# One layer of causal attention and a factored FFN on 8 cores: the last tile takes a path of its own, and V products come in larger groups

## The chip, the cores and the metric

One Trainium2 chip, the same program on its 8 cores, each with its own two of 16 sequences; nothing is exchanged between cores. The metric is the device time of the slowest core in microseconds (us). Engines are named as in the profile: PE is TensorE, PEld its weight loads, DVE VectorE, ACT ScalarE, POOL GpSimd, SP SyncE, which issues most DMAs.

## The reference

Input x is [16, 2048, 1024] in f32. One layer is computed:

```
h = layernorm(x)
q, k, v = h@Wq+bq, h@Wk+bk, h@Wv+bv        # 16 heads of q, 4 of k and v, 64 wide
q, k = rotary(q), rotary(k)
a = softmax(causal(q k^T / 8)) v           # each k/v head serves 4 q heads
x = x + layernorm(a@Wo + bo)
W_real, W_imag = unfold(G1_R,G2_R), unfold(G1_I,G2_I)      # 512 x 512 each
r, i = split(layernorm(x))
f = concat(r@W_real.T - i@W_imag.T + b_r, r@W_imag.T + i@W_real.T + b_i)
x = x + layernorm(f)
```

## The kernel before, in words

A core works through 32 tiles of 128 rows (g = 0 to 31, 16 for each sequence; i = g % 16). For each tile: statistics of x and a normalised bf16 copy xb (POOL); its transpose xt; three products of 512 columns (qkv, 8 contraction steps each); rotation (DVE `rot`, POOL `rotp`); transposes of q and k; scores, exponentials, V products, `rec` and `norm` on DVE into ctxs; its transpose ctxt ("ctd"); two products with Wo (halves nb = 0, 1); bias added (`we`, L1041), layernorm statistics (`st2`, L887; then aggregate and epsilon on DVE, power on POOL), x1 on DVE (L1067); statistics again; x1b (POOL, L1334); its transpose x1t ("x1d"); two FFN products; copied out of PSUM to fo (`fe`, L1094), statistics `st4`, power `r4` (L1289), `x2` on DVE (L1119), the shifts `m4` on POOL (L1314, L1320), `y` on POOL (L1327), stored by SP (L1410). The tile sizes make the dense work of every tile the same, while attention grows with i.

Attention of a tile is cut into units: (g, H, idx, blk), H one of two groups of 8 q heads, blk a block of 128 keys, the diagonal one first; i + 1 blocks for each H, 544 units in all. A unit is one score event "s" (L822: two matmuls of 64 rows side by side, b = 0, 1, into two PSUM banks; there are two such pairs of banks, so at most two units lie between TensorE and ScalarE) and one exponential on ACT (L1170, 128x1024) into the buffer esb. The V products run by phases: phase j = 2H + b takes the exponentials of one b over all blocks, so its length is i + 1 products; a product "av" is four matmuls of 65 columns (L843). Exponentials of b = 0 lie in a ring of EA_SLOTS, those of b = 1, which are read a phase later, in one of EB_SLOTS.

TensorE works in two modes: scores and paired dense steps ("d", two different jobs on rows 0 to 63 and 64 to 127) use half the rows each, V products, transposes and full dense steps ("f") all 128. A stretch in the second mode is a visit below.

The order of every engine's work is fixed by `plan()` (L83 to L516) before the kernel is built: a small simulation with a cost for each operation (PE_AV 35 ns a matmul, PE_SWITCH 105 ns a change of mode, 1014 ns an exponential) that picks, at each point of its time, the ready event of the best priority. For DVE, ACT, POOL and SP these priorities are in the table `side`: engine, priority, occupancy, duration, list, inputs. For TensorE they are in the loop `while clock["PE"] <= t` (L359 on): in half-row mode a score comes first, if its banks are free and the ring has room (`can_s`); then a change of mode if a transpose waits, if at least AV_GROUP products are ready, or if some are and the ring is full (`room`); then a pair of dense steps. In full mode: transposes, then V products, until none is ready, or a score is possible and 3 x AV_GROUP are done. Among dense jobs `next_job` takes the lowest g + offset (q, w, f in `kn`). `look` and `early` decide how long a single dense job waits for a partner. The engines then carry out these lists with semaphore waits; `unmet` leaves out a wait that is already implied.

The transposes of tiles from the third on are DMA transposes on SP (`ctd` L1395, `x1d` L1405 among them); x, q and k of the first tiles are turned by TensorE with an identity matrix and copied out of PSUM by DVE (`xp`/`xc`, `kp`/`kc`, `qp`/`qc`; L778, L786, L795, L924 to L933).

## Time and profile before

| | us |
|---|---|
| median of 3 runs | 906.72 (906.62 to 950.24) |
| profiled execution | 907.1 |
| its span, slowest core (core 4) | 905.6 |
| spans of the 8 cores | 896.8 to 905.6 |
| busy: PE / ACT / DVE / POOL | 789.8 / 622.0 / 586.5 / 529.3 |

The profiled execution is one run; the span goes from the first to the last instruction of a core. PE's busy time counts matmuls from their start to a modelled end, so it overstates how full TensorE is. The first 60 us load and prepare weights, the last 42 finish the last tile.

### The profile page before, as it was taken

Reading aid. Unit: us, or ns where it says so; the run is one execution under the profiler, and the core shown is the slowest. Engines: PE = TensorE matmul, PEld = TensorE weight load, DVE = VectorE, ACT = ScalarE, POOL = GpSimd, SP = SyncE. Lnnn points to the kernel's source line nnn. Section 1 sums busy time; section 2 is a strip of 40 time slices with the busy share of each in tenths; the row PEclk is TensorE's granted clock in tenths of the full one; section 3 lists DMA queues with packets and bytes.
Section 4 is the critical chain, followed back from the end, with each engine's and each line's share of the span. In section 5 each row is a group of like instructions: output and inputs, shape, how many; then the busy total and the mean of one; then the engine's idle time right before and its main releaser. Section 6 shows DMA issues by size and latency. Waiting matters only on the chain.

```text
span 905.6 us, 26928 instructions; the slowest of 8 cores (896.8 to 905.6 us)
## 1 busy us (share of the span) xinstructions
PE 789.8 (87%) x9050; PEld 419.6 (46%) x9050; DVE 586.5 (65%) x1351; ACT 622.0 (69%) x681; POOL 529.3 (58%) x753
## 2 busy tenths in 40 slices
PE   2499889999999999988999698999999999898842
PEld 2144435434554555554554344544555455454421
DVE  6778777787674765645578778786865675452241
ACT  2026549248997899899875245877988999898900
POOL 5487675688573656355376748868755564432222
PEclk9799899999999999999999899999999999797875
DMA  9954444345332533123235525435424343121011
GB/s 162 199 94 58 95 99 104 90 100 121 74 85 63 108 87 95 50 52 89 51 74 125 102 81 112 99 97 112 108 53 95 74 98 63 37 37 48 13 36 35
DMA packets 153141, 76.37 MB, mean 84 GB/s; under 512 B 140016, under 2 KB 143248, under 8 KB 153008
## 3 DMA queue, kind: packets, MB, share of 16 engines
q1 hardware_dynamic: 148272, 68.44, 33.5%
q0 software_dynamic: 4736, 6.21, 4.6%
q8 instruction: 76, 1.25, 0.6%
q14 instruction: 57, 0.47, 0.2%
HBM read 29.33 MB, written 16.78 MB: 51 GB/s over the span
## 4 chain that ended last, share of the span: by engine, by line
PE 54%; issue 12%; POOL 10%; DVE 8%; DMA 8%; ACT 6%; DVEq 0%; POOLq 0%; SPq 0%; ACTq 0%
PE dn_ps L736 31%; PE dn_ps L843 11%; PE s_ps L822 10%; POOL rot L1244 4%; ACT e_s L1170 4%; DMA ctxt<-ctxs 2%; DMA wqkv_s<-wqkv 2%; DMA x1t<-x1b 2%; DVE st L887 1%; DVE pb L978 1%; ACT sqs L1152 1%; PE s_ps L736 1%; DVE x1f L1067 1%; PE dn_ps L805 1%; POOL rs L1314 1%
## 5 line engine op out<-in xcount | busy, mean ns | idle before, releaser
L1170 ACT ACTIVATE e_s<-s_ps,cbias 128x1024 bf16<-128x1024 f32 x544 | 567.2, 1114 | 115.8 <-PE s_ps L822 110.2
L736 PE MATMUL dn_ps<-wqkv_s,xt_s 64*128 64x512 bf16 (+1 forms) x1324 | 263.9, 385 | 16.2 <-DVE wqkv_s L903 12.8
L822 PE MATMUL s_ps<-qt_s,kt_s 64*128 64x512 bf16 x1088 | 218.9, 394 | 11.6 <-ACT e_s L1170 10.5
L736 PE MATMUL dn_ps<-wffn_s,x1t 64*128 64x512 bf16 (+1 forms) x974 | 193.4, 398 | 17.9 <-DMA x1t<-x1b 16.8
L843 PEld LDWEIGHTS dn_ps<-v_s,e_s 128*128 128x128 bf16 x4244 | 152.7, 98 | 107.4 <-issue 104.5
L736 PE MATMUL dn_ps<-wo_s,ctxt 64*128 64x512 bf16 (+1 forms) x933 | 191.3, 400 | 9.1 <-DMA ctxt<-ctxs 8.7
L843 PE MATMUL dn_ps<-v_s,e_s 128*128 128x65 bf16 x4244 | 185.2, 196 | 15.5 <-ACT e_s L1170 10.2
L736 PEld LDWEIGHTS dn_ps<-wqkv_s,xt_s 64*128 64x128 bf16 (+1 forms) x1324 | 94.6, 96 | 88.4 <-issue 37.7
L1252 POOL TENSOR_SCALAR_AFFINE_SELECT e_s<-e_s 128x512 bf16<-128x512 bf16 x128 | 80.4, 652 | 58.4 <-ACT e_s L1170 58.2
L1244 POOL TENSOR_TENSOR rot<-pa,pb 128x256 bf16<-128x256 f32 (+1 forms) x96 | 73.2, 762 | 63.8 <-DVE pb L978 63.1
L1152 ACT ACTIVATE sqs<-rot 128x1024 bf16<-128x1024 bf16 x32 | 33.7, 1054 | 108.3 <-POOL rot L1244 108.2
L822 PEld LDWEIGHTS s_ps<-qt_s,kt_s 64*128 64x128 bf16 x1088 | 61.7, 94 | 94.0 <-issue 75.4
L736 PEld LDWEIGHTS dn_ps<-wffn_s,x1t 64*128 64x128 bf16 (+1 forms) x974 | 72.0, 98 | 68.4 <-issue 35.3
L736 PEld LDWEIGHTS dn_ps<-wo_s,ctxt 64*128 64x128 bf16 (+1 forms) x933 | 71.8, 99 | 59.7 <-issue 28.3
L1094 DVE COPY fo<-dn_ps 128x512 f32<-128x512 f32 x63 | 42.3, 685 | 76.2 <-PE dn_ps L736 75.9
L887 DVE BATCH_NORM_STATS2 st<-x1f 128x6 f32<-128x512 f32 x128 | 85.1, 683 | 2.8
L1041 DVE TENSOR_TENSOR x1f<-dn_ps,bob 128x512 f32<-128x512 f32 x61 | 41.2, 687 | 58.5 <-PE dn_ps L736 58.1
L1244 POOL TENSOR_TENSOR rot<-pb,pa 128x256 bf16<-128x256 f32 (+1 forms) x96 | 74.4, 775 | 0.0
L976 DVE TENSOR_TENSOR pa<-dn_ps,cos_s 128x512 f32<-128x512 f32 (+1 forms) x91 | 53.8, 592 | 19.4 <-PE dn_ps L736 18.4
L1289 POOL TENSOR_TENSOR rs<-ve,power 128x1 f32<-128x1 f32 x32 | 17.6, 550 | 71.2 <-DVE ve L890 71.2
L1067 DVE SCALAR_TENSOR_TENSOR x1f<-x1f,rs,xf 128x1024 f32<-128x1024 f32 x32 | 42.3, 1323 | 22.2 <-POOL rs L1275 22.0
L1119 DVE SCALAR_TENSOR_TENSOR x1f<-fo,rs,x1f 128x1024 f32<-128x1024 f32 x32 | 43.4, 1356 | 16.3 <-POOL rs L1289 16.1
(89 smaller groups left out, 761.9 us busy)
## 6 DMA issues: line engine op xcount, KB each, us to landing
...
ctxt<-ctxs SPq DMA_TRANSPOSE x32, 3.2
x1t<-x1b SPq DMA_TRANSPOSE x32, 3.1
kt_s<-rot SPq DMA_TRANSPOSE x30, 2.5
```

Of the source, the lines that this page charges most:

```text
L736: mm = t.matmul(f32_of(job), src, w[rows, m * width + nb * 512:m * width + (nb + 1) * 512], start=start, stop=stop, tile_position=(at, 0))
L822: mm = t.matmul(ps[:, o + 512 * b:o + 512 * b + 512], ktv[rows, H, kv_slot(g, blk)], qt[g % QT_BUFS][rows, 4 * H * 128:(4 * H + 4) * 128], ...
L843: mm = t.matmul(ps[:, o + h * 65:o + (h + 1) * 65], esb[:, es + h * 128:es + (h + 1) * 128], vsb[:, at:at + 65], start=(idx == 0 and h == ...
L887: v.bn_stats(out=dst[:, 6 * nb:6 * nb + 6], in_=src[:, 512 * nb:512 * nb + 512]).then_inc(out_sem, 1)
L976: v.tensor_tensor(out=bass.AP(pa[q % 3], 0, [[512, 128], [64, w], [2, 32], [1, 2]]), in0=src, in1=bass.AP(cost, i * 32, [[512, 128], [0, w ...
L1067: v.scalar_tensor_tensor(out=x1f[g % X1_BUFS][:], in0=x1f[g % X1_BUFS][:], scalar=rs2[g % 2][:, 0:1], in1=xf[g % X_BUFS][:], op0=ALU.mult, ...
L1094: v.tensor_copy(out=fo[:, 512 * nb:512 * nb + 512], in_=f32_of(("ffn", g, nb))).then_inc(v_fe, 1)
L1119: v.scalar_tensor_tensor(out=x1f[g % X1_BUFS][:], in0=fo[:], scalar=rs4[g % 2][:, 0:1], in1=x1f[g % X1_BUFS][:], op0=ALU.mult, op1=ALU.add ...
L1152: a.activation(out=sqs[:], in_=rot[g % 2][:, 0:1024], func=AF.Square, accum_out=qkp[g % 2][:, 0:1]).then_inc(a_sq, 1)
L1170: a.activation(out=bass.AP(esb, ea, [[E_WIDTH, 128], [eb - ea, 2], [1, 512]]), in_=bass.AP(ps, o, [[2048, 128], [512, 2], [1, 512]]), func ...
L1244: op = p.tensor_tensor(out=out, in0=in0, in1=in1, op=ALU.subtract)
L1252: p.affine_select(out=esb[:, es:es + 512], in_=esb[:, es:es + 512], pattern=[[0, 4], [1, 128]], compare_op=ALU.is_ge, fill=zero, base=0, c ...
```

## The change

Constants, knobs and the last tile's place in the planner's table (`most` leaves it out of the DMA transposes, of y on POOL and of its store):

```diff
-EA_SLOTS = 8
+EA_SLOTS = 12
-AV_GROUP = 4
+AV_GROUP = 8
+LAST = NTILES - 1
+MERGE = 500
+WARM = (4, 3, 34, 3)
-    kn = dict(look=500, early=1, full=1, q=0.0, w=1.6, f=2.8)
+    kn = dict(look=300, early=3, full=1, q=0.0, w=1.8, f=2.6)
+    most = tiles[:LAST]
-        "fe": ("DVE", 1, 600, 690, halves, lambda g, nb: (("ffn", g, nb), old("x2", g - 1))),
+        "fe": ("DVE", 1, 600, 690, halves[:2 * LAST], lambda g, nb: (("ffn", g, nb), old("x2", g - 1))),
-        "st4": ("DVE", 3, 610, 690, halves, lambda g, nb: (("fe", g, nb), old("ag4", g - 1))),
+        "st4": ("DVE", 3, 610, 690, halves, lambda g, nb: (("fe" if g < LAST else "ffn", g, nb), old("ag4", g - 1))),
-        "y": ("POOL", 4, 1090, 1117, tiles, lambda g: (("x2", g), ("m4", g))),
+        "y": ("POOL", 4, 1090, 1117, most, lambda g: (("x2", g), ("m4", g))),
-        "ctd": ("SP", 0, 1200, DMA_TR, tiles, lambda g: (("norm", g, 3), old("wo", g - 2, 1))),
-        "x1d": ("SP", 0, 1200, DMA_TR, tiles, lambda g: (("x1b", g), ("fsub", 3), old("ffn", g - 2, 1))),
+        "ctd": ("SP", 0, 1200, DMA_TR, most, lambda g: (("norm", g, 3), old("wo", g - 2, 1))),
+        "x1d": ("SP", 0, 1200, DMA_TR, most, lambda g: (("x1b", g), ("fsub", 3), old("ffn", g - 2, 1))),
...
-        "yo": ("SP", 2, 420, 3500, tiles, lambda g: (("y", g),)),
+        "cc": ("DVE", 0, 600, 690, tiles[LAST:], lambda g: (("cp", g), ("wo", g - 2, 1))),
+        "x1c": ("DVE", 0, 600, 690, tiles[LAST:], lambda g: (("x1p", g), ("ffn", g - 2, 1))),
+        "yo": ("SP", 2, 420, 3500, most, lambda g: (("y", g),)),
```

The order on TensorE: transposes of the last tile's ctx and x1 ("cp", "x1p"), idle matmuls ("warm", their number from WARM), a rule for the time after the last V product (`tail`: full dense steps, one job after the other), and a V product's wait for exponentials merged with those of the products behind it that have been ready for MERGE ns:

```diff
+            tail = a_next == n_avs and not parked and lane[64] is None and (lane[0] is None or not lane[0][64])
...
             if mode == 64:
                 if can_s:
                     act = "s"
                 elif tr or n_av >= AV_GROUP or (n_av and not room):
+                    act = "switch"
+                elif tail and (fresh or lane[0] is not None):
...
                 elif can_s:
                     act = "switch"
+                elif tail:
+                    act = "f" if fresh or lane[0] is not None else None
...
+                if tr[0] in ("cp", "x1p") and WARM[0]:
+                    order["PE"].append(("warm", WARM[1 if tr[0] == "cp" else 3]))
...
-                order["PE"].append(("av", a_next))
+                if group == 0 or u >= known:
+                    known = max(u, max((AVS[a_next + k][4] for k in range(n_av)
+                                        if done["e", AVS[a_next + k][4]] <= t - MERGE), default=u)) + 1
+                order["PE"].append(("av", a_next, known))
...
+                if a_next == n_avs and WARM[0]:
+                    order["PE"].append(("warm", WARM[0]))
...
+                if ended and w["job"] == ("wo", LAST, 1) and w["job"] in done and WARM[0]:
+                    order["PE"].append(("warm", WARM[2]))
...
+    order["ACT"] += [("y", LAST, nb) for nb in range(2)]
+    order["SP"] += [("yo", LAST, nb) for nb in range(2)]
```

The instructions:

```diff
+                elif name == "cp":
+                    g = ev[1]
+                    if unmet(v_norm, 4 * (g + 1)):
+                        t.wait_ge(v_norm, 4 * (g + 1))
+                    wait_bank(ev)
+                    for c in range(8):
+                        mm = t.transpose(bf16_of(ev, c * 128, (c + 1) * 128), ctxs[g % 2][:, c * 128:(c + 1) * 128], eyeb[:])
+                    mm.then_inc(p_cp, 1)
+                elif name == "x1p":
+                    g = ev[1]
+                    if unmet(g_x1b, g + 1):
+                        t.wait_ge(g_x1b, g + 1)
+                    wait_bank(ev)
+                    for c in range(8):
+                        mm = t.transpose(bf16_of(ev, c * 128, (c + 1) * 128), x1b[g % 2][:, c * 128:(c + 1) * 128], eyeb[:])
+                    mm.then_inc(p_x1p, 1)
+                elif name == "warm":
+                    if unmet(a_e, len(UNITS)):
+                        t.wait_ge(a_e, len(UNITS))
+                    for _ in range(ev[1]):
+                        t.matmul(s_ps[:, 0:512], eyeb[:], wo[:, 0:512], start=True, stop=True)
...
-                    if unmet(a_e, u + 1):
-                        t.wait_ge(a_e, u + 1)
                     if idx == 0:
                         if unmet(g_mask, 4 * g + j + 1):
                             t.wait_ge(g_mask, 4 * g + j + 1)
+                    if unmet(a_e, ev[2]):
+                        t.wait_ge(a_e, ev[2])
+                    if idx == 0:
...
+                elif name == "cc":
+                    if unmet(p_cp, 1):
+                        v.wait_ge(p_cp, 1)
+                    if unmet(p_wo[0], g - 1):
+                        v.wait_ge(p_wo[0], g - 1)
+                    if unmet(p_wo[1], g - 1):
+                        v.wait_ge(p_wo[1], g - 1)
+                    v.tensor_copy(out=ctxt[:, side_of(g)], in_=bf16_of(("cp", g))).then_inc(v_cc, 1)
...
                 elif name == "st4":
                     nb = ev[2]
-                    if unmet(v_fe, 2 * g + nb + 1):
-                        v.wait_ge(v_fe, 2 * g + nb + 1)
                     if unmet(v_mv4, g):
                         v.wait_ge(v_mv4, g)
-                    stats(st4, fo, nb, v_st4)
+                    if g == LAST:
+                        if unmet(p_ffn[nb], g + 1):
+                            v.wait_ge(p_ffn[nb], g + 1)
+                        v.bn_stats(out=st4[:, 6 * nb:6 * nb + 6], in_=f32_of(("ffn", g, nb))).then_inc(v_st4, 1)
+                    else:
+                        if unmet(v_fe, 2 * g + nb + 1):
+                            v.wait_ge(v_fe, 2 * g + nb + 1)
+                        stats(st4, fo, nb, v_st4)
...
-                    v.scalar_tensor_tensor(out=x1f[g % X1_BUFS][:], in0=fo[:], scalar=rs4[g % 2][:, 0:1],
-                                           in1=x1f[g % X1_BUFS][:], op0=ALU.mult, op1=ALU.add).then_inc(v_x2, 1)
+                    if g == LAST:
+                        for nb in range(2):
+                            cs = slice(512 * nb, 512 * nb + 512)
+                            v.scalar_tensor_tensor(out=x1f[g % X1_BUFS][:, cs], in0=f32_of(("ffn", g, nb)),
+                                                   scalar=rs4[g % 2][:, 0:1], in1=x1f[g % X1_BUFS][:, cs],
+                                                   op0=ALU.mult, op1=ALU.add).then_inc(v_x2, 1)
+                    else:
+                        v.scalar_tensor_tensor(out=x1f[g % X1_BUFS][:], in0=fo[:], scalar=rs4[g % 2][:, 0:1],
+                                               in1=x1f[g % X1_BUFS][:], op0=ALU.mult, op1=ALU.add).then_inc(v_x2, 1)
...
+                elif name == "y":
+                    g, nb = ev[1:]
+                    cs = slice(512 * nb, 512 * nb + 512)
+                    if unmet(v_x2, g + nb + 1):
+                        a.wait_ge(v_x2, g + nb + 1)
+                    if unmet(g_n4, g + 1):
+                        a.wait_ge(g_n4, g + 1)
+                    a.activation(out=x1f[g % X1_BUFS][:, cs], in_=x1f[g % X1_BUFS][:, cs], func=AF.Identity,
+                                 scale=1.0, bias=rs4[g % 2][:, 2:3]).then_inc(a_y, 1)
```

"cc" and "x1c" copy the turned tile out of PSUM into ctxt and x1t (DVE, 128x1024 bf16); "x1c" is like "cc". Wo and FFN of the last tile wait for these copies in place of the DMA. SP stores the last tile in two halves of 512 columns, each after its half of y on ACT.

## Rows read from the trace of the kernel before

**Rows 1.** Busy time of each engine in a heavy and a light stretch.

```profile
240.00:460.00 220.00, 207.42 (x2595) 114.71 (x2593) 132.15 (x305) 198.14 (x211) 121.14 (x173) 0.98 0.33 78
460.00:620.00 160.00, 144.10 (x1552) 74.20 (x1550) 128.78 (x312) 88.17 (x100) 115.61 (x168) 0.97 0.43 102
```

The columns are the stretch, its length, then PE, PEld, DVE, ACT and POOL, each busy us and instructions, the granted clock, the DMA share and GB/s.

**Rows 2.** Waits: whole span, then 240 to 460 us, then 620 to 863 us.

```profile
PEld dn_ps L843 <- issue: 104.5, 269, 2.5
...
ACT e_s L1170 <- PE s_ps L822: 19.7, 24, 3.7
...
ACT e_s L1170 <- PE s_ps L822: 16.7, 27, 1.9
```

The columns are us in total, times and the longest.

**Rows 3.** Groups of instructions: V products on the main banks.

```profile
L843 PE MATMUL dn_ps<-v_s,e_s 128*128 128x65 bf16 x4244 | 185.2, 196 | 15.5 <-ACT e_s L1170 10.2 <-DVE pb L978 3.3 <-POOL e_s L1252 0.9
```

**Rows 4.** Timeline of PE around one visit: start, length, instructions.

```profile
305.44 0.40 PE L822 MATMUL s_ps<-qt_s,kt_s 64*128 64x512 bf16 x2
305.77 0.66 PE L843 MATMUL dn_ps<-v_s,e_s 128*128 128x65 bf16 x16
306.36 0.39 PE L822 MATMUL s_ps<-qt_s,kt_s 64*128 64x512 bf16 x2
306.59 0.38 PE L736 MATMUL dn_ps<-wffn_s,x1t 64*128 64x512 bf16 x1
```

**Rows 5.** Timeline around a burst of 12 products (in brackets the idle time before).

```profile
698.10 1.65 PE L843 MATMUL dn_ps<-v_s,e_s 128*128 128x65 bf16 x48
...
700.23 4.21 ACT L1170 ACTIVATE e_s<-s_ps,cbias 128x1024 bf16<-128x1024 f32 x4 [1.25 <-PE s_ps L822]
```

**Rows 6.** Timeline of the end, from the last norm to the last store.

```profile
863.51 0.42 DVE L1028 TENSOR_TENSOR ctxs<-dn_ps,recipd 128x256 bf16<-128x256 f32 x1
...
868.25 6.67 PE L736 MATMUL dn_ps<-wo_s,ctxt 64*128 64x512 bf16 x32 [4.67 <-DMA ctxt<-ctxs]
...
875.04 1.29 DVE L1041 TENSOR_TENSOR x1f<-dn_ps,bob 128x512 f32<-128x512 f32 x2 [5.92 <-PE dn_ps L736]
...
883.77 1.20 POOL L1334 TENSOR_SCALAR x1b<-x1f,rs 128x1023 bf16<-128x1023 f32 x1 [0.24 <-POOL rs L1266]
...
888.53 6.77 PE L736 MATMUL dn_ps<-wffn_s,x1t 64*128 64x512 bf16 x32 [13.61 <-DMA x1t<-x1b]
...
896.62 1.28 DVE L887 BATCH_NORM_STATS2 st<-fo 128x6 f32<-128x512 f32 x2
...
899.40 1.28 DVE L1119 SCALAR_TENSOR_TENSOR x1f<-fo,rs,x1f 128x1024 f32<-128x1024 f32 x1 [0.87 <-POOL rs L1289]
899.46 1.36 POOL L1314 TENSOR_SCALAR rs<-rs,mv 128x1 f32<-128x1 f32 x1 [0.23 <-POOL rs L1289]
...
901.39 1.12 POOL L1327 TENSOR_SCALAR x1f<-x1f,rs 128x1024 f32<-128x1024 f32 x1 [0.17 <-POOL rs L1320]
902.58 0.34 SPq L1410 DMA_DIRECT2D y<-x1f  x1
```

**Rows 7.** Stretches of 2 us at the end, columns as in rows 1.

```profile
864.00:866.00 2.00, 0.00 (x0) 0.00 (x0) 2.00 (x4) 0.00 (x0) 0.00 (x0) 1.00 0.36 71
...
868.00:870.00 2.00, 1.75 (x9) 1.14 (x11) 1.12 (x1) 0.00 (x0) 1.62 (x3) 0.50 0.00 0
```

**Rows 8.** Timeline: q of an early tile turned by TensorE and copied.

```profile
61.42 0.62 PE L795 MATMUL dn_ps<-eyeb,rot 128*128 128x128 bf16 x8
62.14 0.69 DVE L933 COPY qt_s<-dn_ps 128x1024 bf16<-128x1024 bf16 x1 [0.78 <-PE dn_ps L795]
```

**Rows 9.** Timeline: a bias add from PSUM beside a shift on POOL.

```profile
195.17 0.67 DVE L1041 TENSOR_TENSOR x1f<-dn_ps,bob 128x512 f32<-128x512 f32 x1
...
195.36 0.26 POOL L1266 TENSOR_SCALAR rs<-rs,mv 128x1 f32<-128x1 f32 x1
```

**Rows 10.** Line 1138 on ACT: min, median, max in ns, first and last start.

```profile
L1138 ACT ACTIVATE wffn_s<-s_ps x4: 597/618/645, 12.4 to 15.3; 128x512 bf16<-128x512 f32 x4
L1138 ACT ACT_TABLE_LOAD  x1: 1283/1283/1283, 11.1 to 11.1; - x1
```

49 lines of the change are left out of this document (38 added, 11 removed).

## The prediction

> **What bounds the kernel now.** I read the busy times of two stretches first, then the waits, then the timeline of the end. There are two kinds of stretch. In the light one (the first key blocks of a sequence, 460 to 620 us) TensorE is busy 144.1 of 160 us and ScalarE only 88.2: TensorE and VectorE (128.8) set the pace. In the heavy one (240 to 460 us) ScalarE is busy 198.1 of 220 us and TensorE 207.4: both are near full, and ScalarE's exponentials come first [rows 1]. The waits say what is lost there: ScalarE waited for a score 19.7 us in one heavy stretch and 16.7 us in the other, and TensorE's weight loads sat ahead of a V product 269 times, 104.5 us in all [rows 2]. 269 is my count of the visits to V products: 4244 matmuls on the main banks are 1061 products, so about 3.9 products a visit [rows 2, 3]. The rest is the end. From the last norm (863.51 + 0.42 = 863.93) everything is one chain until the last store, 905.6 - 863.9 = 41.7 us in which each engine waits for another [rows 6].
>
> **The end, term by term** (profiled execution: 907.1 us, span 905.6, so 1.5 lies around the span; the median of the runs, 906.7, is 0.4 under it).
> 1. Turning ctx. Now 863.93 to 868.25, 4.32 us, by a DMA [rows 6]. On TensorE: 8 transposes take 0.62 us, the copy out of PSUM starts 0.72 us after the first and takes 0.69 [rows 8]; with 0.1 us to be seen at either end, 1.6. VectorE has tile 30's two fo copies, each as long as a bias add (0.65), queued at that moment, and they may stand before the new copy: +0.5. Gain 2.2 (bounds 1.6 to 2.7).
> 2. Wo product. Its 16 steps took 6.67 us, 0.42 each, because the granted clock had fallen to 0.50 (1.2 GHz) in the idle gap before, from 1.00 [rows 6, 7]. Rows 4 show the price at 2.4 GHz: a score and the product step behind it start 0.22 apart (306.36, 306.59). With idle matmuls ahead and 3 behind the transposes the gap is gone: 16 x 0.216 = 3.46. Gain 3.2 (0 if the clock falls all the same).
> 3. The halves of Wo now end together, so both bias adds (1.29) and both statistics (1.28) follow the last matmul [rows 6]. In the tail the new rule runs one half after the other; add and statistics of the first (1.3) lie under the second (1.73). Tile 30's closing work on VectorE is pushed into the same place: half a us lost. Gain 0.8 (0 to 1.3).
> 4. Turning x1. 884.97 to 888.53 is 3.56 [rows 6]; by the sum of 1 it is 1.6, and VectorE is idle. Gain 1.9.
> 5. FFN product. 6.77 to 3.46, 3.3 if at full clock. The 34 idle matmuls last 34 x 0.216 = 7.3 us; from the end of Wo to the end of x1b is now 10.05, by then 9.2. So some 1.9 us of idleness and the transposes are left before the product, and the clock may fall in some cores. I take 0.8 off. Gain 2.5 (0 to 3.3).
> 6. After the last matmul (895.3). Now 7.3 us to the store's issue at 902.58 [rows 6]. The fo copies go: statistics read PSUM, the first under the second half of FFN. Counted from the last matmul: 0.1, one statistics 0.69, then 1.5 to the start of x2 as now (897.90 to 899.40), so x2 starts at 2.3 and its halves of about 0.65 end at 2.95 and 3.6. GpSimd's shift took 1.36 because it stood behind x2: they begin at 899.46 and 899.40 and end together [rows 6]. A VectorE operation with one operand in PSUM does not hold it up: during the bias add at 195.17 a shift of the same size took 0.26 [rows 9]. The last x2 reads PSUM, so the shift lasts 0.26 from 2.35, and y can start 0.57 after it as now (900.82 to 901.39): 3.2. A 128x512 activation took 0.62 [rows 10]: the halves end at 3.8 and 4.45, issue at 4.5. Gain 2.8 (1.7 if the shift is blocked as now), and 0.2 from a smaller last store.
> Whether y's function needs a table of its own no row shows. From the rows it costs 0 to 1.28 (the one load, [rows 10]); I take 0, as ScalarE has been idle since the last exponential and a load would stand ahead of the wait. The Trainium skill ("ScalarE: Activation LUTs", section "Table sets: the hidden batching unit") says that identity is in every set as filler, so by the page no load is made and the sum is the same; the trace agrees so far that Copy, Square and Exp share one load.
> Sum: 2.2 + 3.2 + 0.8 + 1.9 + 2.5 + 2.8 + 0.2 = 13.6. Bounds: about 6, with both products slow, to 16.
>
> **Groups of 8 and the ring of 12.** One visit costs TensorE about 0.2 us: score 305.44, 16 V matmuls from 305.77, next score 306.36, that is 0.92 us, of which the score takes 0.21 and 16 V matmuls 16 x 0.0325 = 0.52 (48 of them span 1.65, of which the last one's own length is 0.2: 0.031 each) [rows 4, 5]. If 269 visits become some 160, TensorE saves 22 us of work. The threshold is reached only in phases of 8 products and more, so in light tiles it is the absence of paired dense work or a full ring that starts a visit; both come later with 12 slots. About a third of the visits saved fall in the light stretches, where TensorE is on the path: gain 7. In the heavy ones 14 us of TensorE work go, but ScalarE is the bound and only its 36 us of waits for scores can shrink: I take 6. Against it stands the cap: a visit goes on until no product is ready or, with a score possible, 3 x AV_GROUP products: 12 now, 24 then. The burst of 12 at 698.10 already left ScalarE idle 1.25 us, until 700.23 [rows 5]. I count 27 such bursts in TensorE's timeline. With four products more (16 is the longest phase) each lasts 0.5 us longer; half of that meets a ScalarE without a spare score: 27 x 0.53 x 0.5 = 7 lost. Merged waits on exponentials save little: a visit of 48 without waits and of 16 with them fit the same slope. They cost where ScalarE runs behind the plan: 0 to 0.5 us a visit; taken as 0, because the same visit waited for its last exponential anyway. The other knobs (look, early, w, f) only re-order dense work; no row prices them, -5 to +5, taken as 0. The slots cost memory and no time. Net for the body: -7 - 6 + 7 = -6. Its ends are far apart: -22 (all switch time on the path) to +20.
>
> 907.1 - 13.6 - 6 = 887.5 us.
>
> **Rivals.**
> A. The bursts starve ScalarE (the other side). Place: the phases of 9 to 16 products in the heavy stretches; price: the visits really run to 24 products, 12 x 0.13 = 1.6 us more than now. 27 x 1.6 = 43, less 12 for visits saved: 907.1 - 13.6 + 31 = 925. It ends slower than before from 0.95 us a burst on. For it: most of ScalarE's waits over 0.7 us for a score in the heavy stretches follow such a burst, as the one shown does [rows 5]. Against: a phase has at most 16 products and the next one must have its exponentials, its mask and a free bank. Chance 0.05.
> B. The body gives nothing: visits saved lie where ScalarE or VectorE is the bound, or the bursts eat them. 907.1 - 13.6 = 893.5, up to 900 with bursts of 0.5 us all felt. For it: 128.8 of 160 us of VectorE even in the light stretch. Chance 0.30.
> C. The idle matmuls don't hold the clock. If only FFN is slow: 887.5 + 2.5 = 890. If the clock is already low at the end of attention, as it may be in the sparse last heads, Wo stays slow and the 34 idle matmuls take 34 x 0.42 = 14.3 us, 5 us beyond the end of x1b, so FFN starts late: 887.5 + 3.2 + 5 = 895.7. Against: the clock is 1.00 when attention ends and for 2 us behind it [rows 7]. Chance 0.12.
> D. The body gains its full price, as TensorE's slack turns into ScalarE's: 893.5 - 18 = 875.5. Chance 0.10.
> My forecast, the end as summed and the body at -1 to -12, has the remaining 0.43.
>
> **How the numbers follow.** Likeliest case: 887.5, its own range 881 to 893. The range of all reaches into B and D: 875 to 900, which leaves out about 0.17. A change under 2% (18 us) can hardly be told from none by a measurement of this kernel; faster by over 2% means under 888.6. That holds for half of my forecast's case and a little more (0.25), all of D (0.10), little of C and some of B's lower side and of a body better than summed (0.13): 0.48. Slower by over 2% needs over 924.9, the upper half of A: 0.02. The rest, 0.50, is within 2%.
>
> **What would show it.** Right, if in the changed profile the DMA transposes of the last tile are gone, Wo and FFN of tile 31 take 3.4 to 3.6 us at a granted clock of 1.00, the last shift of GpSimd takes 0.26, the end after the last norm is 27 to 29 us, the waits ahead of V products fall to about 160, and ScalarE's waits for scores in the heavy stretches stay near 36 us. Wrong, if the clock column shows 0.50 under Wo or FFN, if x1's transposes wait for the idle matmuls, if visits stay above 220, or if ScalarE's waits for scores in the heavy stretches rise by more than 14 us; then attention ends later than 863 and the end alone carries the gain.

## The result, and the profile after

The changed kernel takes 903.3 us (median of 10 runs) where the kernel before, beside it, takes 906.8: a ratio of 0.9956, 95% interval 0.994 to 0.9972. It is 3.5 us faster, and the forecast was 887.5, with 900 as its upper end. The profiled execution took 902.6 us, its span 901.0 (core 3). I read the end first, since 13.6 of the 19.6 us forecast were to come from there. The timeline of its slowest core, from the last norm on, in the columns of rows 6:

```profile
873.64 0.42 DVE L1100 TENSOR_TENSOR ctxs<-dn_ps,recipd 128x256 bf16<-128x256 f32 x1
874.32 0.61 PE L837 MATMUL dn_ps<-eyeb,ctxs 128*128 128x128 bf16 x8 [0.28 <-DVE ctxs L1100]
875.03 0.69 DVE L988 COPY ctxt<-dn_ps 128x1024 bf16<-128x1024 bf16 x1 [0.97 <-PE dn_ps L837]
875.98 3.61 PE L770 MATMUL dn_ps<-wo_s,ctxt 128*128 128x512 bf16 x16 [0.41 <-DVE ctxt L988]
879.43 7.50 PE L851 MATMUL s_ps<-wo_s,eyeb 128*128 128x512 bf16 x34
882.70 1.28 DVE L1139 SCALAR_TENSOR_TENSOR x1f<-x1f,rs,xf 128x1024 f32<-128x1024 f32 x1 [0.87 <-POOL rs L1368]
882.77 1.35 POOL L1400 TENSOR_SCALAR rs<-rs,mv 128x1 f32<-128x1 f32 x1 [0.17 <-POOL rs L1368]
887.45 1.21 POOL L1427 TENSOR_SCALAR x1b<-x1f,rs 128x1023 bf16<-128x1023 f32 x1 [0.24 <-POOL rs L1359]
888.80 0.61 PE L845 MATMUL dn_ps<-eyeb,x1b 128*128 128x128 bf16 x8 [1.87 <-POOL x1b L1427]
890.35 3.61 PE L770 MATMUL dn_ps<-wffn_s,x1t 128*128 128x512 bf16 x16 [0.29 <-DVE x1t L996]
894.07 0.70 DVE L1174 BATCH_NORM_STATS2 st<-dn_ps 128x6 f32<-128x512 f32 x1 [1.03 <-PE dn_ps L770]
896.28 1.41 DVE L1199 SCALAR_TENSOR_TENSOR x1f<-dn_ps,rs,x1f 128x512 f32<-128x512 f32 x2 [0.87 <-POOL rs L1382]
896.34 0.26 POOL L1407 TENSOR_SCALAR rs<-rs,mv 128x1 f32<-128x1 f32 x1 [0.23 <-POOL rs L1382]
897.18 1.34 ACT L1249 ACTIVATE x1f<-x1f,rs 128x512 f32<-128x512 f32 x2 [26.50 <-DVE x1f L1199]
897.97 0.95 SPq L1505 DMA_DIRECT2D y<-x1f  x2
```

Both DMA waits of [rows 6] are gone, and each product takes 3.61 us where it took 6.67 and 6.77. From the last norm's end (874.06) to the span's end are 26.9 us; they were 41.7. The end gave 14.8 us. The clock, in stretches under the Wo product, under the idle matmuls and under the FFN product (columns as in rows 1, the third number from the end is the granted clock):

```profile
876.00:880.00 4.00, 4.00 (x19) 1.84 (x20) 1.69 (x3) 0.00 (x0) 0.00 (x0) 1.00 0.02 4
880.00:888.00 8.00, 6.93 (x33) 2.93 (x30) 4.38 (x9) 0.00 (x0) 3.27 (x5) 1.00 0.00 0
890.00:892.00 2.00, 1.71 (x9) 0.81 (x9) 0.20 (x1) 0.00 (x0) 0.00 (x0) 1.00 0.00 0
```

It is 1.00 (2.4 GHz) where [rows 7] had 0.50. So the rest of the gain was lost ahead of the last norm: that ends at 874.06 in the slowest core, 863.9 before. The mean over the eight cores went from 859.4 to 869.1, 9.7 us later. The busy times of the two stretches of [rows 1], after:

```profile
240.00:460.00 220.00, 204.87 (x2555) 112.08 (x2551) 131.13 (x304) 192.47 (x209) 120.69 (x174) 0.97 0.33 75
460.00:620.00 160.00, 141.93 (x1548) 76.78 (x1545) 126.56 (x303) 85.76 (x96) 111.02 (x168) 0.95 0.48 101
```

ScalarE gets less done in both: 192.5 us against 198.1 in the heavy stretch, 85.8 against 88.2 in the light one. The waits say for what it stood; whole span, then 240 to 460, then 620 to 863 us:

```profile
ACT e_s L1263 <- PE s_ps L877: 158.5, 119, 6.8
PEld dn_ps L899 <- issue: 105.0, 251, 1.4
...
ACT e_s L1263 <- PE s_ps L877: 22.4, 23, 2.4
...
ACT e_s L1263 <- PE s_ps L877: 35.7, 26, 6.7
```

The second line counts TensorE's waits ahead of V products, which the prediction took for the visits and put at some 160: it is 251, where it was 269 [rows 2]. (The planner's lists, which fix the order, hold 222 visits with V products in them, where they held 247.) And ScalarE's wait for scores in the last stretch more than doubled, from 16.7 to 35.7 us, the longest from 1.9 to 6.7. The timeline around one such wait, in tile 30:

```profile
812.00 3.76 PE L899 MATMUL dn_ps<-v_s,e_s 128*128 128x65 bf16 x72
...
815.70 0.61 PE L877 MATMUL s_ps<-qt_s,kt_s 64*128 64x512 bf16 x4
...
816.24 1.12 ACT L1263 ACTIVATE e_s<-s_ps,cbias 128x1024 bf16<-128x1024 f32 x1 [2.91 <-PE s_ps L877]
```

A visit of 18 products, which runs past the end of a phase into the next one, lasts 3.76 us (at the 0.031 us a matmul of the burst in [rows 5] its 72 would take some 2.3; the rest is waits inside it). The scores come behind it, and ScalarE has been idle for 2.91 us. The burst of 12 in [rows 5] left it idle 1.25.

Two instruments serve in all that follows. One is the mean over the cores at which the last norm ends ("last norm"): it leaves out the end. The other is the planner's own clock: `plan()` computes for its order when it expects the last norm; it knows nothing of the granted clock. For the kernel before it says 826.2 us, for the changed one 828.5: the planner itself expected the new order to be 2.3 us later. The chip is 33.2 us behind the plan in the one and 40.6 in the other.

### The profile page after: what moved, and what is told of

It reads as the page before. It is cut to its first block, busy times and chain, and to the rows that moved or that the text cites. A ratio compares the mean times of both kernels' runs of the same rounds, so it can differ in the third digit from the quotient of the medians.

```text
span 901.0 us, 27103 instructions; the slowest of 8 cores (893.3 to 901.0 us)
## 1 busy us (share of the span) xinstructions
PE 789.1 (88%) x9139; PEld 425.8 (47%) x9139; DVE 588.2 (65%) x1352; ACT 624.3 (69%) x683; POOL 519.4 (58%) x752
## 4 chain that ended last, share of the span: by engine, by line
PE 54%; ACT 11%; issue 11%; POOL 8%; DMA 8%; DVE 6%; SPq 1%; ACTq 0%; DVEq 0%; POOLq 0%
PE dn_ps L770 31%; PE dn_ps L899 11%; ACT e_s L1263 9%; PE s_ps L877 9%; POOL rot L1337 3%; DMA xf<-x 2%; DMA wqkv_s<-wqkv 2%; ACT sqs L1236 1%; DMA ctxt<-ctxs 1%; DMA xt_s<-xb 1%; DMA x1t<-x1b 1%; DVE st L943 1%; DVE pb L1050 1%; PE dn_ps L860 1%; PE s_ps L770 1%
## 5 line engine op out<-in xcount | busy, mean ns | idle before, releaser
L770 PE MATMUL dn_ps<-wqkv_s,xt_s 64*128 64x512 bf16 (+1 forms) x1445 | 257.9, 384 | 18.3 <-DVE wqkv_s L959 14.2
L770 PE MATMUL dn_ps<-wo_s,ctxt 64*128 64x512 bf16 (+1 forms) x940 | 185.8, 393 | 8.2 <-DMA ctxt<-ctxs 6.7
L770 PE MATMUL dn_ps<-wffn_s,x1t 64*128 64x512 bf16 (+1 forms) x928 | 188.6, 398 | 4.4 <-DMA x1t<-x1b 3.6
L770 PEld LDWEIGHTS dn_ps<-wqkv_s,xt_s 64*128 64x128 bf16 (+1 forms) x1445 | 97.4, 95 | 90.7 <-issue 35.9
L1345 POOL TENSOR_SCALAR_AFFINE_SELECT e_s<-e_s 128x512 bf16<-128x512 bf16 x128 | 85.4, 691 | 55.3 <-ACT e_s L1263 55.1
L770 PEld LDWEIGHTS dn_ps<-wffn_s,x1t 64*128 64x128 bf16 (+1 forms) x928 | 68.5, 98 | 53.1 <-issue 20.7
L1166 DVE COPY fo<-dn_ps 128x512 f32<-128x512 f32 x59 | 39.7, 685 | 71.9 <-PE dn_ps L770 71.9
L1048 DVE TENSOR_TENSOR pa<-dn_ps,cos_s 128x512 f32<-128x512 f32 (+1 forms) x94 | 56.2, 598 | 23.3 <-PE dn_ps L770 22.0
L1368 POOL TENSOR_TENSOR rs<-ve,power 128x1 f32<-128x1 f32 x32 | 17.6, 551 | 71.7 <-DVE ve L946 71.3
L1382 POOL TENSOR_TENSOR rs<-ve,power 128x1 f32<-128x1 f32 x32 | 17.6, 551 | 70.0 <-DVE ve L946 70.0
L1050 DVE TENSOR_TENSOR pb<-dn_ps,sin_s 128x512 f32<-128x512 f32 (+1 forms) x94 | 56.0, 596 | 0.0
```

The costliest lines, as they stand in the source:

```text
L770: mm = t.matmul(f32_of(job), src, w[rows, m * width + nb * 512:m * width + (nb + 1) * 512], start=start, stop=stop, tile_position=(at, 0))
L1048: v.tensor_tensor(out=bass.AP(pa[q % 3], 0, [[512, 128], [64, w], [2, 32], [1, 2]]), in0=src, in1=bass.AP(cost, i * 32, [[512, 128], [0, w ...
L1050: v.tensor_tensor(out=bass.AP(pb[q % 3], 0, [[512, 128], [64, w], [2, 32], [1, 2]]), in0=src, in1=bass.AP(sint, i * 32, [[512, 128], [0, w ...
L1166: v.tensor_copy(out=fo[:, 512 * nb:512 * nb + 512], in_=f32_of(("ffn", g, nb))).then_inc(v_fe, 1)
L1345: p.affine_select(out=esb[:, es:es + 512], in_=esb[:, es:es + 512], pattern=[[0, 4], [1, 128]], compare_op=ALU.is_ge, fill=zero, base=0, c ...
```

## The experiments

All edits are against the changed kernel. The kernels were measured in five groups, each beside its own runs of the kernel before (907.2, 906.9, 906.9, 907.2 and 911.1 us), so ratios are compared, not medians; a difference in us between two kernels is that of their ratios times 907, if nothing else is said. A last norm and an end are those of one execution. Kernels with the same order up to the last tile show how far that scatters: 859.4, 860.6 and 858.5 us at the last norm of the kernel before, tail_only and tail_warm38, and 869.1, 869.3 and 867.9 of the changed kernel, no_merge and nowarm. "Old knobs" are the kernel before's look, early, w and f; merged waits are left out where `known = u + 1` stands.

### The end alone, and the parts of the body

tail_only keeps only the last tile's part:

```diff
-EA_SLOTS = 12
+EA_SLOTS = 8
-AV_GROUP = 8
+AV_GROUP = 4
-    kn = dict(look=300, early=3, full=1, q=0.0, w=1.8, f=2.6)
+    kn = dict(look=500, early=1, full=1, q=0.0, w=1.6, f=2.8)
...
-                if group == 0 or u >= known:
...
+                known = u + 1
```

> The changed kernel with groups of 4, ring of 8, the old knobs and a wait for each product's own exponential: only the last tile's path is left of the change. Theory (the end gains 14 to 15 us, the body of the change lost about 10): attention ends as before (859 us mean over cores), time 892 us, ratio 0.984 to before. Rival (the end's parts disturb what lies ahead, the body is innocent): 903 us, ratio 0.996.

Measured 897.1 us, ratio 0.9902 (0.9864 to 0.9941). Last norm 860.6, as before (859.4). The time lies between the 892 of its theory and the 903 of its rival. So the end alone is worth 9 to 10 us (in the profiled executions it is 11.9 us shorter, behind a last norm 1.2 later), and in the changed kernel the body part takes 5 to 6 of them back. The end is 29.7 to 29.9 us long here, not 26.9, for two reasons. In this order the last FFN steps of tile 30 stand behind the last V product, so that VectorE's two fo copies of tile 30 stand ahead of ctx's copy: the Wo product starts 2.8 us after the last norm (1.9 in the changed kernel), and x1b ends 9.6 us after the Wo product's end (9.1). That is 1.4 of the 2.7 us in the slowest core. The other 1.2 is the FFN product, which starts at half clock. Its timeline on TensorE and two stretches in it:

```profile
881.30 1.25 PE L849 MATMUL s_ps<-wo_s,eyeb 128*128 128x512 bf16 x3
882.41 4.85 PE L768 MATMUL dn_ps<-wffn_s,x1t 128*128 128x512 bf16 x16
```

```profile
884.00:885.00 1.00, 1.00 (x4) 0.37 (x3) 0.00 (x0) 0.00 (x0) 0.00 (x0) 0.53 0.00 0
885.00:886.00 1.00, 1.00 (x6) 0.43 (x5) 0.36 (x1) 0.00 (x0) 0.00 (x0) 1.00 0.00 0
```

The 34 idle matmuls ended 2.51 us before x1's transposes here, 1.87 in the changed kernel, where the product took 3.61 us in six cores and 5.14 in two.

no_merge is the last hunk of that diff alone.

> The changed kernel, order of all engines unchanged, but each V product waits for its own exponential again. If merged waits cost the body its 10 us: 893 to 895 us and TensorE waits less for exponentials ahead of V products. If bursts or knobs do: within 2 us of the changed kernel, 903 us.

902.2 us, 0.9937 (0.9913 to 0.9961), the interval overlapping the changed kernel's; last norm 869.3 against 869.1. Merging the waits cost about nothing, as the prediction took it.

g4r8 keeps the new knobs and the merging and takes the groups and the ring back (so the longest visit is 12 again).

```diff
-EA_SLOTS = 12
+EA_SLOTS = 8
-AV_GROUP = 8
+AV_GROUP = 4
```

> The changed kernel with groups of 4 and ring of 8 (new knobs and merged waits stay). If groups and ring cost the 10 us: 893 us. If the knobs or the merged waits do: 900 to 905 us or more.

917.2 us, 1.0106 (1.0076 to 1.0136): 19 us over tail_only by the ratios. They differ by the knobs and the merging, and the merging was free where it was tried.

g8r12_oldk is the mirror image: groups, longest visit and ring as changed, knobs old, no merging.

```diff
-    kn = dict(look=300, early=3, full=1, q=0.0, w=1.8, f=2.6)
+    kn = dict(look=500, early=1, full=1, q=0.0, w=1.6, f=2.8)
...
+                known = u + 1
```

> The last tile's path, groups of 8 and ring of 12, with the old knobs and no merged waits: tail_only plus the change named in its title. Theory (groups and ring by themselves lengthen attention, the new knobs win part of it back): the plan's own attention end is 7.7 us later than that of tail_only, so 905 to 910 us, that is worse than the changed kernel. Rival (the new knobs are what costs): 897 to 899, as tail_only.

917.3 us, 1.0117 (1.0089 to 1.0146), 7 us above the upper end of what was expected. The groups and the ring cost 20 us with the old knobs, the new knobs cost 19 us with the old groups, and together they cost 5 to 6. That is no sum of parts. What is common to both halves is that `plan()` makes a new order (its own clock already shows 11.8 and 7.7 of these us); the next question was which of its differences the chip feels.

### The longest visit

cap12 changes one bound of the changed kernel:

```diff
-                elif n_av and not (can_s and group >= 3 * AV_GROUP):
+                elif n_av and not (can_s and group >= 12):
```

> The changed kernel with the cap of a visit at 12 products in place of 24 (groups of 8, ring of 12, merged waits and knobs stay). If bursts of 13 to 21 products starve ScalarE: its waits for scores from 620 us on fall from 36 us to under 20, time 895 us. If not: 901 to 905.

903.5 us, 0.9962 (0.9947 to 0.9977): no difference. Its end was 3.0 us longer (29.9, FFN 5.05 us), its last norm 1.0 us earlier. ScalarE's waits for scores from 620 to 863 us went from 35.7 to 29.4 us in the slowest core, not under 20, so most of them have another cause than the bursts of 13 and more. In the changed kernel's own surroundings shorter visits won nothing that counts.

g4r8_cap24 is tail_only with 24 for that bound (`group >= 24`).

> tail_only with one number changed: a visit goes on to 24 products in place of 12 while a score is possible (threshold 4, ring 8). If long visits are what makes groups of 8 costly: 905 to 910 us, and ScalarE's waits for scores from 240 us on rise by 5 us or more. If the threshold or the ring is: 897 to 899.

905.0 us, 0.9982 (0.9965 to 0.9999), 7 us over tail_only by the ratios; last norm 12.0 later, of which the plan's clock already shows 9.8. ScalarE's waits for scores from 800 to 862 us, in each one's slowest core, tail_only and then g4r8_cap24:

```profile
ACT e_s L1261 <- PE s_ps L875: 5.1, 13, 0.7
```

```profile
ACT e_s L1261 <- PE s_ps L875: 11.1, 11, 2.0
```

The waits double while their number does not grow: fewer and longer holes, as in the burst shown above.

### Threshold and ring one at a time

thr8_cap12_r8 is tail_only with the threshold at 8 alone; g4r12_oldk is tail_only with the ring at 12 alone (`EA_SLOTS = 12`); g8r8_oldk is tail_only with `AV_GROUP = 8`, so threshold 8 and longest visit 24 with the ring at 8. The edit of the first:

```diff
-                elif tr or n_av >= AV_GROUP or (n_av and not room):
+                elif tr or n_av >= 8 or (n_av and not room):
```

> tail_only with one number changed: a visit to the V products starts at 8 ready products in place of 4; longest visit 12, ring 8, old knobs, no joined waits. Theory X (the threshold is harmless, since lack of a dense pair starts most visits; the loss of the body part lies in the longer visit and in the order of the work that follows from it): the plan puts the last norm at 822.8 us against 826.2 in tail_only, so 894 to 900 us beside tail_only's 897. Rival Y (products that are held back until 8 are ready make the norms and the ring late, which starves ScalarE whatever the visit's length): 905 us or more, with ScalarE's waits for scores well above tail_only's.

> tail_only with one number changed: 12 slots in the ring of the first heads' exponentials in place of 8. The plan's order changes and its last norm moves from 826.2 to 830.1 us. Theory X (the ring moves the time only by the new order that the planner makes with it): 901 to 907 us. Rival Z (the 12 slots themselves cost): 912 us or more. Rival W (12 slots let ScalarE run ahead and pay): 895 us or less.

> The groups of 8 as changed (threshold 8 and longest visit 24), with the ring left at 8 slots; old knobs, no joined waits. Differs from the 917.3 us kernel by the ring alone and from thr8_cap12_r8 by the longest visit alone. Theory X (the longest visit costs, the ring costs nothing by itself): the plan puts the last norm at 830.1; with the lag behind the plan of 35 to 42 us and an end of 28 us that is 902 to 910 us. Rival Z (the 12 slots themselves cost, by what lies in the ring when a visit comes): 897 to 900 us, and g4r12_oldk then comes out at 912 or more.

896.3 (0.9873), 898.0 (0.9886) and 907.3 us (0.9999, 0.9978 to 1.002). In the time, the threshold alone costs nothing and the ring alone costs nothing (g4r12_oldk lies below the 901 to 907 of its theory). At the last norm they are 3.0 and 5.0 us later than tail_only; their ends, 27.0 and 27.7 us for 29.8, give that back, as tile 30's FFN steps are done sooner in their orders and the FFN product keeps its clock. The longest visit at 24 costs 11 us between the first and the third, and the ring on top of that another 11 (g8r12_oldk), which alone it doesn't.

For the threshold the planner's lists say why. Before, of 300 changes to full-row work (with or without V products in them), 168 come because no pair of dense steps is there, 50 for full dense steps, 29 for transposes, 48 at the threshold and 5 for a full ring; after, of 261, it is 175 for want of a pair and 14 at the threshold. In the tiles with 9 key blocks and more the count before is 114 for want of a pair and 36 at the threshold. With the threshold alone at 8 the lists hold 242 visits with V products in them, where tail_only has 247. Raising a threshold that starts one visit in six can't take away two in five.

### The same rule, another order

The next kernels hold the rules of the visits and change the order, or the other way about, as far as the plan's clock tells. cap8_tail is tail_only with 38 idle matmuls and the longest visit at 8; tail_warm38 is tail_only with 38 idle matmuls alone.

```diff
-WARM = (4, 3, 34, 3)
+WARM = (4, 3, 38, 3)
...
-                elif n_av and not (can_s and group >= 3 * AV_GROUP):
+                elif n_av and not (can_s and group >= 8):
```

> tail_only with 38 idle matmuls after Wo in place of 34. In tail_only FFN took 4.9 us in half of the cores, as 2.5 us of idleness lay ahead of it. If the gap ahead is what drops the clock: FFN 3.6 in all cores, 895.8 us. If more idle matmuls only push the transposes back: 897 or more.

> tail_only with 38 idle matmuls in place of 34 at the third place and the longest visit cut from 12 to 8 products. If the length of a visit is what the body pays for (24 cost 8 us against 12), the cut gives again: the plan puts the last norm at 811.2 us, 15 earlier than tail_only's; with the same lag of 32 to 36 us and an end of 28.5 us this gives 880 to 887 us, faster than both kernels. Rival (visits of 12 already lie beside ScalarE's queue of scores, and shorter visits only add mode switches of some 0.2 us each): 896 to 903 us.

896.6 us (0.987, 0.9828 to 0.9913) and 887.1 us (0.9771, 0.9697 to 0.9845). With 38 the FFN product takes 3.61 us in every core of both and the end is 28.4 to 29.0; in tail_only they were some 4.9 and 29.8. cap8_tail looked like the proof that short visits pay. cap8_w17 and c12_w17 are these two kernels with w at 1.7 in place of 1.6, which changes how Wo's steps rank among the dense jobs and nothing else:

```diff
-    kn = dict(look=500, early=1, full=1, q=0.0, w=1.6, f=2.8)
+    kn = dict(look=500, early=1, full=1, q=0.0, w=1.7, f=2.8)
```

> cap8_tail (887.1 us) with w from 1.6 to 1.7: the longest visit is 8 as there, and only the order differs. The plan puts the last norm at 837.4 us against 811.2. Theory P (order): 903 to 913 us, so that the gain of cap8_tail is the order that it came upon. Rival L (length of the visits): 884 to 892 us.

> tail_warm38 (896.6 us; longest visit 12, groups of 4, ring 8, 38 idle matmuls) with one weight of the planner changed, w from 1.6 to 1.7, which shuffles the order of the dense work. The plan puts the last norm at 835.7 us against 826.2. Theory P (what an edit of the body does to the time is mostly the order that the planner happens on, and its own clock shows that order's worth): 902 to 910 us. Rival L (the visits' length is what counts, and the order is worth little): 894 to 899 us, as tail_warm38.

921.9 us (1.0176, 1.0136 to 1.0216) and 906.4 us (0.9992, 0.9972 to 1.0011). Each pair is alike in every rule of the visits; the first is 35 us apart, the second 10 (by the medians; 37 and 11 by the ratios). The plan's clock had said 26 and 9.5; the first came out above the 903 to 913 expected. My reading of cap8_tail as a gain by short visits fell: with w at 1.7 the kernel with visits of 8 is the slower one, by 17 us.

c24_w17 is c12_w17 with the bound at 24; here the plan's clock hardly moves (835.7 to 836.8).

> c12_w17 with the longest visit raised from 12 to 24. Here the plan sees no difference: last norm at 836.8 us against 835.7. Theory P (the plan's order alone): the same as c12_w17 within 3 us. Rival L (long visits cost on the chip what the plan doesn't see, since the scores queue behind them): 6 us or more above c12_w17.

913.6 us, 1.008 (1.0055 to 1.0105), 8 us over c12_w17, as rival L said. The bound makes a new order here too, though one that the plan's clock holds for equal. c24_eq does it once more, with a ring of 12 and other knobs, beside tail_warm38 (plan 825.2 and 826.2):

```diff
-    kn = dict(look=300, early=3, full=1, q=0.0, w=1.8, f=2.6)
+    kn = dict(look=500, early=4, full=1, q=0.0, w=1.89, f=2.95)
```

> A second pair for the length of the visits with the plan's clock held: groups of 4, ring 12, 38 idle matmuls, longest visit 24, and knobs (look 500, early 4, w 1.89, f 2.95) with which the plan puts the last norm at 825.2 us, beside 826.2 in tail_warm38 (896.6 us; longest visit 12). Theory P alone (order): 893 to 899 us. Theory P and L (order, and 5 to 10 us that long visits cost on the chip and not in the plan): 901 to 908 us, with ScalarE's waits for scores in 800 to 862 us at 10 us or more a core, as in every kernel with 24 so far (12 or less had 5 to 7.4).

912.3 us, 1.0013 (0.9988 to 1.0038) against 0.987, 13 us; last norm 878.1 against 858.5. This pair differs in more than the bound, so it doesn't tell length from order: g8r12_cap8 below, with visits of 8, has the plan's clock of tail_warm38 as well and is 6 us slower than it. ScalarE's waits for scores from 800 to 862 us, slowest core:

```profile
ACT e_s L1261 <- PE s_ps L875: 13.2, 14, 3.4
```

g8r12_cap8 has the changed kernel's groups and ring, old knobs, longest visit 8; g8r12_cap8_best is the same with knobs for which the plan's clock is the earliest of 400 random sets.

```diff
-    kn = dict(look=300, early=3, full=1, q=0.0, w=1.8, f=2.6)
+    kn = dict(look=700, early=4, full=1, q=0.0, w=1.83, f=2.58)
```

> The changed kernel's groups of 8 and ring of 12 with the old knobs, no joined waits, 38 idle matmuls, and the longest visit cut from 24 to 8. The plan puts the last norm at 826.4 us, where tail_warm38 has 826.2 and the same kernel with 24 has 833.9. Theory P (order): 894 to 902 us. Rival L (length): 890 or less, as the shortest visits; rival R (groups of 8 with 12 slots cost by themselves, whatever the longest visit): 908 us or more.

> The changed kernel's groups of 8 and ring of 12 with the longest visit 8, 38 idle matmuls, no joined waits, and the knobs (look 700, early 4, w 1.83, f 2.58) for which the plan puts the last norm earliest among 400 sets drawn at random: 808.8 us, against 828.5 in the changed kernel and 811.2 in cap8_tail. Theory P (the time follows the plan's order, with a lag of 34 to 50 us so far, plus an end of 28.5 us): 871 to 887 us. Rival R (the groups of 8 with 12 slots cost by themselves some 10 us against what the plan says): 890 to 897 us. If the lag grows to 50 us or more as the plan is picked for its own clock, 888 us too: the last norm of the trace tells that apart from R only by its waits.

900.2 us (0.9934, 0.9913 to 0.9956) and 886.8 us (0.9745, 0.9693 to 0.9796). The second is 2.5% faster than the kernel before, and 2.1% faster than the changed kernel by the ratio of the two ratios (the latter is worked out, not measured side by side). Groups of 8 with 12 slots are not slow in themselves, with a longest visit of 8. Its two stretches:

```profile
240.00:460.00 220.00, 209.91 (x2724) 119.28 (x2736) 142.43 (x335) 200.47 (x217) 129.38 (x189) 0.98 0.39 82
460.00:620.00 160.00, 140.37 (x1501) 76.95 (x1509) 126.41 (x301) 90.51 (x101) 114.59 (x167) 0.95 0.44 103
```

ScalarE does 217 and 101 operations where the changed kernel has 209 and 96. In the heavy stretch all engines are busier (TensorE 209.9 us for 204.9, VectorE 142.4 for 131.1); in the light one TensorE and VectorE are as busy as before (140.4 for 141.9, 126.4 for 126.6), and ScalarE gets 5 operations more done beside them.

### The idle matmuls alone

```diff
-WARM = (4, 3, 34, 3)
+WARM = (0, 0, 0, 0)
```

> The changed kernel without idle matmuls, same order of all else. If they hold the clock: Wo and FFN take 6.7 us each in place of 3.6, time 909 to 910 us. If the clock would stay up by itself: 903.

908.4 us, 1.0014 (0.9996 to 1.0032), 5 us over the changed kernel. TensorE's timeline, and five stretches:

```profile
873.58 5.30 PE L770 MATMUL dn_ps<-wo_s,ctxt 128*128 128x512 bf16 x16 [1.05 <-DVE ctxt L988]
888.08 1.01 PE L845 MATMUL dn_ps<-eyeb,x1b 128*128 128x128 bf16 x8 [9.20 <-POOL x1b L1427]
890.04 5.80 PE L770 MATMUL dn_ps<-wffn_s,x1t 128*128 128x512 bf16 x16 [0.94 <-DVE x1t L996]
```

```profile
872.00:876.00 4.00, 2.95 (x15) 1.33 (x15) 0.69 (x1) 0.00 (x0) 0.00 (x0) 0.75 0.32 131
...
880.00:884.00 4.00, 0.00 (x0) 0.00 (x0) 2.75 (x6) 0.00 (x0) 1.90 (x2) 1.00 0.00 0
...
884.00:886.00 2.00, 0.00 (x0) 0.00 (x0) 1.02 (x4) 0.00 (x0) 0.49 (x1) 0.56 0.00 0
886.00:888.00 2.00, 0.00 (x0) 0.00 (x0) 0.00 (x0) 0.00 (x0) 1.53 (x3) 0.50 0.00 0
...
890.00:892.00 2.00, 1.96 (x5) 0.73 (x6) 0.00 (x0) 0.00 (x0) 0.00 (x0) 0.50 0.00 0
```

Wo takes 5.30 and FFN 5.80, not the 6.7 expected. That is 1.7 and 2.2 us more than with idle matmuls, and the transposes of x1 take 0.4 more: 4.3, the whole of 31.2 against 26.9. So of the end's 14.8 us about 4 are the clock's, held by matmuls whose result nobody reads.

### All bodies in one table

Times in us; "end" is from the last norm to the span's end, mean of the cores, "lag" is last norm less plan, "late" the part of the lag that is added between tile 25's x1 and the last norm, "long" the visits of 13 products and more in the order.

| kernel | threshold, longest visit, ring | knobs | plan | last norm | end | lag | late | long | ratio |
|---|---|---|---|---|---|---|---|---|---|
| before | 4, 12, 8 | old | 826.2 | 859.4 | 41.6 | 33.2 | 4.9 | 1 | 1 |
| changed | 8, 24, 12 | new | 828.5 | 869.1 | 27.3 | 40.6 | 9.5 | 33 | 0.9956 |
| tail_only | 4, 12, 8 | old | 826.2 | 860.6 | 29.8 | 34.4 | 4.6 | 1 | 0.9902 |
| tail_warm38 | 4, 12, 8 | old | 826.2 | 858.5 | 28.4 | 32.3 | 4.2 | 1 | 0.987 |
| g4r8 | 4, 12, 8 | new | 838.0 | 882.6 | 27.6 | 44.6 | 10.9 | 2 | 1.0106 |
| cap12 | 8, 12, 12 | new | 825.4 | 868.1 | 29.9 | 42.7 | 11.7 | 2 | 0.9962 |
| g8r12_oldk | 8, 24, 12 | old | 833.9 | 883.9 | 27.2 | 50.0 | 8.0 | 29 | 1.0117 |
| g4r8_cap24 | 4, 24, 8 | old | 836.0 | 872.6 | 26.9 | 36.6 | 7.8 | 27 | 0.9982 |
| g8r8_oldk | 8, 24, 8 | old | 830.1 | 872.9 | 27.0 | 42.8 | 12.4 | 30 | 0.9999 |
| thr8_cap12_r8 | 8, 12, 8 | old | 822.8 | 863.6 | 27.0 | 40.8 | 5.3 | 1 | 0.9873 |
| g4r12_oldk | 4, 12, 12 | old | 830.1 | 865.6 | 27.7 | 35.5 | 7.3 | 3 | 0.9886 |
| cap8_tail | 4, 8, 8 | old | 811.2 | 851.8 | 28.6 | 40.6 | 4.0 | 4 | 0.9771 |
| c12_w17 | 4, 12, 8 | w 1.7 | 835.7 | 869.6 | 28.5 | 33.9 | 7.1 | 1 | 0.9992 |
| c24_w17 | 4, 24, 8 | w 1.7 | 836.8 | 881.0 | 27.0 | 44.2 | 13.8 | 27 | 1.008 |
| cap8_w17 | 4, 8, 8 | w 1.7 | 837.4 | 885.6 | 28.4 | 48.2 | 6.9 | 2 | 1.0176 |
| g8r12_cap8 | 8, 8, 12 | old | 826.4 | 867.8 | 28.4 | 41.4 | 5.4 | 2 | 0.9934 |
| g8r12_cap8_best | 8, 8, 12 | other | 808.8 | 848.4 | 28.9 | 39.6 | 7.9 | 4 | 0.9745 |
| c24_eq | 4, 24, 12 | other | 825.2 | 878.1 | 27.0 | 52.9 | 14.9 | 27 | 1.0013 |

Over the 16 different orders the plan's clock and the last norm go together (correlation 0.87, slope 1.1), but the lag runs from 32 to 53 us. Part of that goes with the long visits: with 24, "late" is 7.8 to 14.9, with 12 or 8 it is 4.0 to 7.9, save in two kernels with the new knobs (10.9 and 11.7). In that part of the kernel the phases have 10 to 16 products, so only there can a visit get long often. ScalarE's waits for scores from 800 to 862 us, mean of the cores, are 9.8 to 12.4 us in every kernel of the table with 24 and 4.5 to 7.4 in all others. So long visits do make ScalarE wait, by some 5 us in that part. What they cost in the time is less clear, as every change of the bound changed the order too.

The end depends on the order as well. It is 26.9 to 27.7 us where no FFN step of tile 30 stands behind the last V product, 28.4 to 28.9 where some do and 38 idle matmuls keep the clock up in all or most cores, and 29.8 to 29.9 where some do and there are 34 (tail_only, cap12).

The rest of the lag I can't price. One stall from g8r12_oldk, whose lag is 50 (timeline of core 7), shows the kind:

```profile
258.32 0.39 PE L875 MATMUL s_ps<-qt_s,kt_s 64*128 64x512 bf16 x2
259.90 1.65 PE L768 MATMUL dn_ps<-wffn_s,x1t 64*128 64x512 bf16 x6 [1.19 <-DMA x1t<-x1b]
261.13 0.84 PE L875 MATMUL s_ps<-qt_s,kt_s 64*128 64x512 bf16 x2
...
262.13 1.11 ACT L1261 ACTIVATE e_s<-s_ps,cbias 128x1024 bf16<-128x1024 f32 x1 [2.15 <-PE s_ps L875]
```

A dense step stands in TensorE's list ahead of a transposed tile's landing and waits 1.19 us for the DMA; the score behind it in the list waits too, and ScalarE stands 2.15 us. TensorE had been busy for 2.3 of the 4 us from 254 to 258; the granted clock is 0.50 from 259 to 265 us, so that the six steps behind the wait take 1.65 us, and ScalarE waits 1.30 us once more at 264.54.

## Why the prediction was wrong

**The end came out close to its sum in every term.** Forecast and measured gain, profiled executions, slowest cores:

| term | forecast | measured | from |
|---|---|---|---|
| 1 turning ctx | 2.2 | 2.4 | 4.32 to 1.92 (874.06 to 875.98) |
| 2 Wo product | 3.2 | 3.1 | 6.67 to 3.61 |
| 3, 4 halves of Wo, turning x1 | 0.8 + 1.9 | 2.9 | 13.61 to 10.76 between the products |
| 5 FFN product | 2.5 | 3.2 | 6.77 to 3.61 (5.14 in two cores) |
| 6 after the last matmul | 2.8 + 0.2 | 3.3 | 10.3 to 7.0 |
| sum | 13.6 | 14.8 | 41.7 to 26.9 |

Some of this is luck. Terms 1 and 3 set 0.5 us each aside for tile 30's closing work on VectorE, and in the changed order none of it stood there; nothing in the prediction foresaw that. Where it does stand there and the clock holds (tail_warm38), the end went from 41.6 to 28.4 us, a gain of 13.2. And the 0.8 us that term 5 set aside for a fall of the clock were not needed in the slowest core.

The shift of term 6 took 0.26 us, as argued from [rows 9]. y on ScalarE took 0.7 a half for the 0.62 of [rows 10], and the trace has no table load there. The Trainium skill ("GPSIMD Engine Reference", section "1. Specifications") says that GpSimd shares its SBUF interfaces with VectorE, with contention where a VectorE instruction has two SBUF inputs; the trace agrees: L1400 beside x1, whose two tensors lie in SBUF, took 1.35 us, and L1407 beside x2, one of whose tensors lies in PSUM, 0.26.

**The step that failed is the body: "if 269 visits become some 160", and the net of -6.** Three things stood in its place.
1. The waits that I had counted as visits went to 251 (the visits in the planner's lists from 247 to 222), since a visit begins mostly where no dense pair is ready, which the threshold doesn't touch. I had written that sentence for the light tiles and then counted the saving as if the heavy ones were ruled by the threshold; there too want of a pair is the rule. At 0.2 us a visit, 18 to 25 visits fewer are 4 to 5 us of TensorE, not 22. The Trainium skill ("TensorEngine Tiling (Array Packing)", section "Key Properties") says that a change of tiling mode drains TensorE; the price in [rows 4] agrees with some cost of that kind. It was the count that was wrong.
2. "The other knobs only re-order dense work; no row prices them, -5 to +5, taken as 0." Every edit of threshold, cap, ring or knob makes the planner come upon another order, and orders are worth far more than that: w from 1.6 to 1.7 alone cost 10 us in one pair and 35 in another. The changed kernel's edits of threshold, bound, ring and knobs were each such a shuffle. Here they came out at +5 to +6 us in the time and +9.7 at the last norm, 2.3 of which the plan's clock shows. How much of the rest each edit has in it is not shown.
3. The bursts: I took 27 of them at four products and 0.5 us more, half felt, 7 us, because a phase has at most 16 products. In the changed order 33 visits have 13 products or more (up to 21), where there was one, and 32 of them run on from one phase into the next. The longer bound cost 8 us at nearly the same plan's clock (c24_w17), and 7, 11 and 17 us in three pairs where the plan's clock moved too (g4r8_cap24, g8r8_oldk, g8r12_oldk against g8r12_cap8). Between cap12 and the changed kernel it cost nothing in the time and 1.0 us at the last norm. So its price in the changed kernel is not shown; what is shown are ScalarE's waits for scores that go with it.

**The rivals.** B (nothing from the body, 893.5 to 900) is what tail_only measures, 897, but the changed kernel went past it: the body took. A's mark is there, more than 14 us of extra waits in the heavy stretches (22.4 + 35.7 for 19.7 + 16.7, +21.7), and so is its mechanism, bursts that run on past a phase and starve ScalarE. Its price is not: A said 31 us lost in the body, it was 5 to 10, and cap12, which cuts the bursts, wins none of it back in the time. C happened in part: FFN was slow in two cores of eight, not in the slowest one, and in all of tail_only's. D is out as a result of this change. That 886.8 us can be had with these groups and this ring (and a longest visit of 8) shows that the size of D's gain was not absurd, only not tied to the groups.

**Open.** Why the lag behind the plan differs by up to 20 us between orders, beyond the long visits. The mean granted clock alone does not set it: from 60 us to 10 us before the last norm it is 0.954 both in g4r12_oldk, with a lag of 35.5 us, and in c24_eq, with 52.9. cap8_w17 ran its 480 to 620 us at a mean granted clock of 0.889 over the cores, cap8_tail at 0.931. Whether such stretches are the cause or the sign of poor orders no run here tells apart.
